# PSUM banks of the row products and the dense jobs as one set of five, given out by a table of expected lifetimes

### What does this kernel compute?

```python
n = layernorm(x)
q, k, v = rope(n @ Wq.T), rope(n @ Wk.T), n @ Wv.T     # 16 heads x 2 x 8; v: 16 heads x 16
o1 = softmax(q1 @ k1.T * scale) @ v                     # per head, 512 x 512 scores
o2 = softmax(q2 @ k2.T * scale) @ v
attn = o1 - lam * o2
attn = attn * rsqrt(mean(attn**2) + eps) * gamma * (1 - LAMBDA_INIT)
x = x + attn @ Wo.T
n = layernorm(x)
x = x + (silu(n @ tern(w1).T) * (n @ tern(w3).T)) @ tern(w2).T
```

### What was edited?

The three banks of `S` and the two of the dense jobs become banks 2 to 6 of one list; `ST` keeps banks 0 and 1. A table made ahead of time walks one iteration's steps in TensorE's order, gives each tile the bank whose expected end is earliest, and marks that bank as held for the tile's entry in `HELD` (in steps); four passes make it repeat from one iteration to the next. TensorE waits for the release of whatever was last on the bank. In the last batch, X2T, A and B take banks by number instead of by the table: X2T the two of `ST`, A and B the five in turn.

```diff
-S_BANKS = [n % 3 for n in range(TILES - 1)] + [1]
...
-BANK = {job[1:]: n % 2 for n, job in enumerate(ORDER)}
+HELD = {"S": 1.0, "ST": 0.9, "OT": 1.5, "MT": 1.4, "X1T": 1.6, "QK": 1.4, "V": 1.4, "AT": 2.5, "OP": 1.5, "X2T": 2.5, "A": 2.5,
+        "B": 1.5, "DN": 1.5}
+POOL_OF = {"ST": (0, 1)}
+SHARED = (2, 3, 4, 5, 6)
+def _banks():
+    free = [0.0] * 7
+    for _ in range(4):
+        bank = {}
+        for t in range(8 * QUADS):
+            k, m = t // 8, t % 8
+            items = ([("S", 16 * ((k + 2) % QUADS) + 2 * m + j) for j in range(2)] + [("ST", 16 * k + 2 * m + j) for j in range(2)]
+                     + [job[1:] for job in JOBS.get(t, ())])
+            for name, n in items:
+                x = min(POOL_OF.get(name, SHARED), key=lambda x: free[x])
+                bank[name, n] = x
+                free[x] = t + HELD[name] + (0.4 * (n % 2) if name in ("S", "ST") else 0)
+        free = [f - 8 * QUADS for f in free]
+    return bank
+BANK = _banks()
...
+        def bank_number(name, n, b):
+            if b == B - 1 and name == "X2T":
+                return n
+            if b == B - 1 and name in ("A", "B"):
+                return 2 + (2 * n + "AB".index(name)) % 5
+            return BANK[name, n]
...
             def take_bank(name, n, b):
...
+                x = bank_number(name, job_slot.get((name, n), n), b)
+                if x in last_on_bank:
+                    used, value = released(*last_on_bank[x])
+                    wait(pe, used, value)
+                last_on_bank[x] = (name, n, b)
+                return banks[x]
...
             def transposed_scores(b, q, m):
...
-                    wait(pe, exp_done, 128 * b + 16 * q + 2 * m + j - 1)
+                    bank = take_bank("ST", 16 * q + 2 * m + j, b)
...
             def scores(b, q, m):
...
-                    n = 16 * q + 2 * m + j
-                    back = next(d for d in range(1, 7) if S_BANKS[(n - d) % TILES] == S_BANKS[n])
-                    wait(pe, s_used, 128 * b + n - back + 1)
+                    bank = take_bank("S", 16 * q + 2 * m + j, b)
```

More of the change, by code:

```diff
@@ L241, in build @@
         wo_raw = late[:, raw_at + EC * 4 * P + EC * E:raw_at + EC * 4 * P + 2 * EC * E].rearrange("p (c e) -> p c e", c=EC)
-        st_bank = [pb(f"st{n}", [P, T], F32) for n in range(2)]
-        s_bank = [pb(f"s{n}", [P, T], F32) for n in range(3)]
+        banks = [pb(f"bank{n}", [P, T], F32) for n in range(7)]
         o_bank = pb("o_bank", [P, T], F32)
-        d_bank = [pb(f"d{n}", [P, T], F32) for n in range(2)]
         ld_x = sem("ld_x")
@@ L311, in rope_count, with released @@
             return ROPE * (b - 1) + 2 + n
-        def job_used(name, n, b):
+        def released(name, n, b):
+            if name == "S":
+                return s_used, TILES * b + n + 1
+            if name == "ST":
+                return exp_done, TILES * b + n + 1
             if name == "OT":
@@ L339, in runs, with job_bank @@
             return att if k < 7 else pre
[L341 to L347, removed]
+        def bank_number(name, n, b):
[4 more added lines that the diff above has]
+            return BANK[name, n]
+        def job_bank(name, n, b):
+            return banks[bank_number(name, n, b)]
         x_v = x.rearrange("b (n p) e -> b p n e", p=P)
@@ L492, in transposed_scores @@
                 for j in range(2):
-                    wait(pe, exp_done, 128 * b + 16 * q + 2 * m + j - 1)
+                    bank = take_bank("ST", 16 * q + 2 * m + j, b)
                     rows = slice(ROWS * (2 * pair + j), ROWS * (2 * pair + j) + ROWS)
-                    pe.matmul(st_bank[j][:, :], k_stack[rows, q, chunk * P:chunk * P + P],
+                    pe.matmul(bank[:, :], k_stack[rows, q, chunk * P:chunk * P + P],
                               q_stack[rows, q, :], start=True, stop=True).then_inc(st_ready, 1)
@@ L502, in scores @@
                 for j in range(2):
-                    n = 16 * q + 2 * m + j
-                    back = next(d for d in range(1, 7) if S_BANKS[(n - d) % TILES] == S_BANKS[n])
-                    wait(pe, s_used, 128 * b + n - back + 1)
+                    bank = take_bank("S", 16 * q + 2 * m + j, b)
                     rows = slice(ROWS * max_slot(m, j), ROWS * max_slot(m, j) + ROWS)
-                    pe.matmul(s_bank[S_BANKS[n]][:, :], q_stack[rows, q, tile * P:tile * P + P],
+                    pe.matmul(bank[:, :], q_stack[rows, q, tile * P:tile * P + P],
                               k_stack[rows, q, :], start=True, stop=True).then_inc(s_ready, 1)
@@ L611, in _ @@
             for c in range(EC):
-                mm = pe.matmul(s_bank[0][:, :], ones[:, :], raw[:, c, :], start=(c == 0), stop=(c == EC - 1))
+                mm = pe.matmul(banks[2][:, :], ones[:, :], raw[:, c, :], start=(c == 0), stop=(c == EC - 1))
             mm.then_inc(qk_sum_ready, 1)
@@ L618, in _ @@
             pe.wait_ge(abs_done, 6)
-            pe.matmul(s_bank[1][:, 0:5], ones[:, :], abs_sums[:, 0:5], start=True, stop=True).then_inc(scale_ready, 1)
+            pe.matmul(banks[3][:, 0:5], ones[:, :], abs_sums[:, 0:5], start=True, stop=True).then_inc(scale_ready, 1)
             pe.wait_ge(vo_split, 2)
@@ L646, in exps @@
                     act.wait_ge(st_ready, 128 * b + 16 * q + n + 1)
-                    act.activation(probs[:, q % 2, chunk, 2 * pair + j, :], st_bank[j][:, :], ACT.Exp,
+                    act.activation(probs[:, q % 2, chunk, 2 * pair + j, :], banks[BANK["ST", 16 * q + n]][:, :], ACT.Exp,
                                    scale=exp_unit).then_inc(exp_done, 1)
@@ L651, in copy_x1T @@
                 act.wait_ge(pre_ready, NPRE * b + PRE_USED["X1T", c] + 1)
-                act.copy(xhT[:, 0, c, :], d_bank[BANK["X1T", c]][:, :]).then_inc(xh_high, 1)
+                act.copy(xhT[:, 0, c, :], banks[BANK["X1T", c]][:, :]).then_inc(xh_high, 1)
             def copy_raw(b, j):
@@ L657, in copy_raw @@
                     act.wait_ge(rope_step, rope_count(b, 0))
-                act.copy(raw[:, j, :], d_bank[BANK["QK", j]][:, :]).then_inc(pre_used, 1)
+                act.copy(raw[:, j, :], banks[BANK["QK", j]][:, :]).then_inc(pre_used, 1)
             def copy_v(b, h):
@@ L663, in copy_v @@
                 act.activation(v_sb[:, b % 2, 2 * h:2 * h + 2, :, 0:VD],
-                               d_bank[BANK["V", h]][:, :].rearrange("p (n h e) -> p n h e", n=2, h=H), ACT.Copy,
+                               banks[BANK["V", h]][:, :].rearrange("p (n h e) -> p n h e", n=2, h=H), ACT.Copy,
                                scale=unscale[:, 0:1]).then_inc(pre_used, 1)
@@ L677, in copy_max_rows @@
                     wait(act, shift_loaded[q % 2], 256 * b)
-                d16 = d_bank[BANK["MT", (q - 1) % 8]][:, :].bitcast(F16)
+                d16 = banks[BANK["MT", (q - 1) % 8]][:, :].bitcast(F16)
                 act.copy(max_rows[:, q % 2, :], d16[0:8, 0:T]).then_inc(mt_used, 1)
@@ L694, in copy_attnT @@
                 act.wait_ge(post_ready, NPOST * b + POST_USED["AT", c] + 1)
-                act.copy(attn_parts[:, 0, c, :], d_bank[BANK["AT", c]][:, :]).then_inc(attn_high, 1)
+                act.copy(attn_parts[:, 0, c, :], banks[BANK["AT", c]][:, :]).then_inc(attn_high, 1)
             def x2_high(b, c):
@@ L776, in row_maxima @@
                     dve.wait_ge(s_ready, 128 * b + 16 * q + 2 * m + j + 1)
-                    dve.tensor_reduce(row_max[:, q % 2, m // 2, max_slot(m, j):max_slot(m, j) + 1], s_bank[S_BANKS[16 * q + 2 * m + j]][:, :], AX.X,
+                    dve.tensor_reduce(row_max[:, q % 2, m // 2, max_slot(m, j):max_slot(m, j) + 1], banks[BANK["S", 16 * q + 2 * m + j]][:, :], AX.X,
                                       ALU.max).then_inc(s_used, 1)
@@ L792, in o_view @@
             def o_view(q):
-                return d_bank[BANK["OT", (q + 2) % 8]][:, :].rearrange("p (n s e) -> p n s e", n=NT, s=4)
+                return banks[BANK["OT", (q + 2) % 8]][:, :].rearrange("p (n s e) -> p n s e", n=NT, s=4)
             def out_recip(b, q):
@@ L819, in xh_low @@
                 dve.wait_ge(xh_high, 2 * b + c + 1)
-                dve.tensor_tensor(xhT[:, 1, c, :], d_bank[BANK["X1T", c]][:, :], xhT[:, 0, c, :],
+                dve.tensor_tensor(xhT[:, 1, c, :], banks[BANK["X1T", c]][:, :], xhT[:, 0, c, :],
                                   ALU.subtract).then_inc(pre_used, 1)
@@ L824, in attn_low @@
                 dve.wait_ge(attn_high, 2 * b + c + 1)
-                dve.tensor_tensor(attn_parts[:, 1, c, :], d_bank[BANK["AT", c]][:, :], attn_parts[:, 0, c, :],
+                dve.tensor_tensor(attn_parts[:, 1, c, :], banks[BANK["AT", c]][:, :], attn_parts[:, 0, c, :],
                                   ALU.subtract).then_inc(post_used, 1)
@@ L833, in residual @@
                 dve.scalar_tensor_tensor(out=x2[:, 2 * h:2 * h + 2, :],
-                                         in0=d_bank[BANK["OP", h]][:, :].rearrange("p (n e) -> p n e", n=2),
```

(9 more changed lines are left out.)

### Where does the old version spend its time?

One profiled execution on the slowest core, in us unless ns is written; L12 is line 12 of the kernel. 1 busy time (PEld: TensorE's weight loads), 2 busy tenths in 40 slices (PEclk: granted clock), 3 DMA queues, 4 the chain that ended last, 5 costly groups with the idle time before them and its releaser, 6 DMA issues. The chain is left out here.

```text
span 1038.9 us, 18247 instructions
## 1 busy us (share of the span) xinstructions
PE 907.7 (87%) x6150; PEld 334.3 (32%) x6150; DVE 874.6 (84%) x1658; ACT 729.9 (70%) x1379; POOL 605.2 (58%) x1110
## 2 busy tenths in 40 slices
PE   4289988889998899989998899989999899989957
PEld 2112222233342333433342333433343333333334
DVE  4997788889988899889988999889987999899224
ACT  2116787778877788678877788678867888778703
POOL 1103854587556855586657854686657855355642
PEclk9656799999999999999999999999999999999978
DMA  5310121102020112002020112002020111000000
GB/s 185 119 44 2 40 75 42 32 32 73 22 62 23 62 52 73 21 32 72 22 83 22 43 52 73 22 32 73 22 82 32 37 48 52 22 3 2 21 21 21
DMA packets 41918, 47.93 MB, mean 46 GB/s; under 512 B 3894, under 2 KB 34402, under 8 KB 41826
## 3 DMA queue, kind: packets, MB, share of 16 engines
q1 hardware_dynamic: 41826, 46.76, 14.1%
HBM read 29.45 MB, written 17.30 MB: 45 GB/s over the span
## 5 line engine op out<-in xcount | busy, mean ns | idle before, releaser
L777 DVE TENSOR_REDUCE row_max<-s 128x1 f32<-128x512 f32 x1024 | 649.4, 682 | 59.3 <-PE s L507 56.2
L647 ACT ACTIVATE probs<-st 128x512 f32<-128x512 f32 x1024 | 556.3, 598 | 150.0 <-PE st L495 143.0
L507 PE MATMUL s<-k_stack,q_stack 32*128 32x512 f16 x1024 | 263.1, 400 | 46.0 <-DVE row_max L777 44.4
L495 PE MATMUL st<-q_stack,k_stack 32*128 32x512 f16 x1024 | 274.2, 394 | 6.7 <-ACT probs L647 0.4
L518 PE MATMUL o_bank<-probs,v_sb 128*17 128x512 f32 x2048 | 277.9, 616 | 0.7 <-ACT o_sb L670 0.7
L507 PEld LDWEIGHTS s<-k_stack,q_stack 32*128 32x128 f16 x1024 | 62.4, 91 | 321.3 <-DVE row_max L777 240.6
L1124 POOL TENSOR_TENSOR o_rms<-o_ms,minus_half 128x8 f32<-128x8 f32 x64 | 106.5, 1663 | 5.0
L1139 POOL TENSOR_TENSOR gT<-x1n,gT 114x512 f16<-114x512 f32 x48 | 55.6, 1158 | 74.4 <-ACT gT L710 74.4
L1105 POOL TENSOR_SCALAR o_mul<-o_scaled,neg_lam 128x128 f32<-128x128 f32 x64 | 39.1, 611 | 99.9 <-DVE o_scaled L803 99.8
L576 PE MATMUL d<-x2T,t 128*114 128x512 f16 x336 | 89.5, 389 | 6.3 <-DVE x2T L840 6.3
L495 PEld LDWEIGHTS st<-q_stack,k_stack 32*128 32x128 f16 x1024 | 70.4, 91 | 69.9 <-ACT probs L647 61.2
(11 more groups left out here) (133 smaller groups left out, 1037.6 us busy)
## 6 DMA issues: line engine op xcount, KB each, us to landing
q_stack<-stack_q SPq DMA_DIRECT2D x64, 128.0 KB, 2.2
k_stack<-stack_k SPq DMA_DIRECT2D x64, 128.0 KB, 2.3
x_pre<-in_x SPq DMA_DIRECT2D x8, 512.0 KB, 4.0
stack_q<-parts SPq DMA_DIRECT2D x8, 512.0 KB, 2.7
stack_k<-parts SPq DMA_DIRECT2D x8, 512.0 KB, 3.2
q_stack<-max_rows SPq DMA_DIRECT2D x256, 2.0 KB
x_res<-in_x SPq DMA_DIRECT2D x8, 512.0 KB, 3.9
out<-x SPq DMA_DIRECT2D x8, 512.0 KB, 2.9
```

Source lines behind the costliest of these rows:

```text
L495: pe.matmul(st_bank[j][:, :], k_stack[rows, q, chunk * P:chunk * P + P], q_stack[rows, q, :], start=True, stop=True).then_inc(st_ready, 1)
L507: pe.matmul(s_bank[S_BANKS[n]][:, :], q_stack[rows, q, tile * P:tile * P + P], k_stack[rows, q, :], start=True, stop=True).then_inc(s_read ...
L647: act.activation(probs[:, q % 2, chunk, 2 * pair + j, :], st_bank[j][:, :], ACT.Exp, scale=exp_unit).then_inc(exp_done, 1)
L777: dve.tensor_reduce(row_max[:, q % 2, m // 2, max_slot(m, j):max_slot(m, j) + 1], s_bank[S_BANKS[16 * q + 2 * m + j]][:, :], AX.X, ALU.max ...
```

### How long did it take before?

| | before |
|---|---|
| median of three runs | 1040.19 us (1038.65 to 1042.39) |
| profiled execution | 1040.77 us, its span 1038.9 us |
| TensorE busy | 907.7 us (87%) |
| VectorE busy | 874.6 us (84%) |
| ScalarE busy | 729.9 us (70%) |
| GpSimd busy | 605.2 us (58%) |
| row maxima, VectorE | 1024 x 682 ns |
| exponentials, ScalarE | 1024 x 598 ns |

### What was expected?

The prediction took TensorE and VectorE, neither full, to hold each other up through three banks. Of 44.4 us of waits 30 would go and half return as gain, 15 us off, giving 1025 us, range 1006 to 1040.

### What happened to the run time?

New time over old: 0.9959, so close to no change.

The changed kernel takes 1036.94 us (1032.10 to 1038.83, 20 runs) against 1040.20 us before (1036.56 to 1043.33, 20 runs): the ratio is 0.9959, 95% interval 0.9947 to 0.9970. It is faster, by 3.3 us in the medians and 0.41% in the ratio, where 15 us had been forecast. The profiled execution has a span of 1032.6 us; VectorE's busy time is the same 874.6 us as before.

The account below looks back on a forecast made before the run.

Parts of the forecast that it names:

- the reduction of 0.64 us against a mean wait of 0.53 us: Row products waiting for row maxima: one reduction of slack, about 0.64 us, covers the mean wait of 0.53 us.
- two thirds of the 44.4 us: TensorE's row products waiting for maxima to free a bank: some two thirds of the waits lose their cause, 30 us.
- five products back where no dense job stands between, else about four: With five shared banks, a row product needs the reduction five or about four products back, instead of three.
- The 44.4 and 56.2 us: TensorE's idle time for row maxima, in 84 waits, and VectorE's for row products, in 85, before the change.
- half of the removed 30 us: Gain from the removed waits of row products: about half of 30 us comes back, 15 us off.
- The reasons it gave: Why only half returns: VectorE then runs at over 92%, and two unchanged transposed-score banks tie TensorE to ScalarE's exponentials.
- TensorE's stall of 1.18 us: A shown stall of TensorE that one reduction of slack, about 0.64 us, would not cover.
- The way to end slower: Products wait behind dense jobs: some 48 jobs add about 0.5 us each, 24 us, giving 1049 us; chance of slower 0.14.

### Why was the prediction right on the waits and wrong on the gain?

**The main cause of the measured outcome.** Two ties (places where TensorE has to wait for another engine) of nearly the same length hold a middle iteration side by side: VectorE's load (about 105 us of work in 115) and the two banks of the transposed products, which ScalarE's exponentials release. The change loosened neither. It gave the row products more room to run ahead of VectorE, so TensorE waited 30.4 us less in that place and the kernel became 3.3 us faster (0.41%). The numbers that show the two ties: the changed kernel takes 1036.9 us; with the row maxima over half of the columns 1012.8; with the transposed products freed of their wait (the exponentials then read a table in SBUF) 1011.8; with both 945.4. One removal alone gives about 25 us, both give 91. The middle iteration goes from 115.4 us to 113.5, 115.2 and 107.1. Much of the whole-kernel gains lies outside the middle. In the profiled executions, up to a mark in iteration 2, in the four middle iterations behind it and after them, the half maxima gave 11.6, 7.5 and 3.1 us, the freed products 13.9, 0.5 and 7.9, and both together 35.6, 32.9 and 21.3, in each part more than the two alone.

**How many waits go: right in the number, partly by luck.** The prediction took the reduction of 0.64 us against a mean wait of 0.53 us and expected two thirds of the 44.4 us, 30 us, to lose their cause. The trace shows 44.4 to 14.0 us, 30.4 less. Setting one reader's time against the mean wait was sound, but the two thirds were worked out from nothing. The table gives less distance than the prediction said (five products back where no dense job stands between, else about four): of the 128 row products of an iteration 4 take the bank of the product five back, 62 of the one four back, 28 of the one three back as before, and 34 that of a dense job. The 44.4 and 56.2 us, which the prediction told of a middle iteration, are totals of the whole run: a middle iteration has 4.0 and 5.7 us of them.

**What a removed wait gives back: wrong, and this is the step that failed.** It put half of the removed 30 us down as gain, 15 us, with no row behind the half. Measured were 3.3 us, about a tenth; in the four middle iterations 14.6 us of these waits went and 2.4 us came of it. The reasons it gave were the right ones: VectorE nearly full, and the banks of the transposed scores unchanged. Only their size was guessed. Two readings of the trace before would have warned of it:

- Was VectorE busy while TensorE waited for it? Yes, in 44.3 of the 44.4 us. At TensorE's stall of 1.18 us that the prediction named, VectorE's stream ran without a gap. With the change TensorE passed that place 0.9 us sooner and VectorE's next reductions started at the same distance as before, to 0.01 us. VectorE's 56.2 us of waiting for row products, which is what a VectorE-bound stretch can win, fell by only 6.9.
- What is the next thing TensorE waits for in its order? The transposed product comes right behind the row product. By TensorE's idle time it waited 0.4 us in all before, where the row product's wait covered it, and 17.3 us after: 16.9 of the 30.4 us came back in that row. By its weight loads it had waited 61.2 us already, and then 98.6. All other rows together gave back the rest: TensorE's idle time was 131.2 us before and 133.6 after. Taking away every bank wait of the row products in the old layout brought 12 us of 44.4, with 15.9 us in the same place.

The Trainium skill (PSUM — Partial Sum Buffer, section "Engine vs sequencer instructions") says that matmuls start and complete in program order. This trace agrees: in the kernel before, the transposed products behind the held row product started with it at 517.05 us, and ScalarE had stood idle 1.10 us for them.

**The way to end slower: its mechanism came, at a small price.** The prediction feared 24 us of stalls of products behind dense jobs, if these hold their banks longer than the table allows. Products do now wait behind dense jobs, 6.1 us for a copied row of maxima and 1.8 us for the scaled heads, and dense jobs behind reductions, 2.6 + 1.2 + 1.2 = 5.0 us. Against that, a wait of 7.6 us of a transposing dense job for that same copy is gone. That is nothing like 24 us: a gate projection really held its bank for about two steps, and the table had allowed it 2.5.

**What the banks are worth.** The same change of layout is worth 3.3 us as it stands, 11.0 us when the transposed products are freed (1022.8 against 1011.8 us), and nothing when VectorE's reductions are halved (1012.6 against 1012.8 us). That fits the two ties: more banks help TensorE run ahead of a loaded VectorE, as far as the exponentials let it. The runs leave two things open. Which part of freeing the transposed products counts, the bank or the nearness to ScalarE: the freed products leave both, and a third bank for them, taken from the five, was not tried. And what holds the middle iteration when neither row nor transposed products wait for a bank: it still took 113.7 us at full load, with VectorE busy 103.7 of them and TensorE standing 5.0 us at one dense job for GpSimd, and no run took that wait away.

### What carries over to other kernels?

A wait is worth its length only if the engine waited for is not itself the pace, and if the next instruction in order would not wait just as long. So look at the releasing engine at the times of the waits and behind them, and read the second wait in the queue, before turning a column of waits into a gain. That VectorE was busy in 44.3 of the 44.4 us is no surprise with all of its banks full; more banks pay where the releasing engine runs dry afterwards, and here VectorE's gaps for row products in a middle iteration went from 5.7 to 4.8 us. When easing one tie and then another each bring little, try both at once: 25, 24 and together 91 us, or 0.2, 1.9 and together 8.3 us in a middle iteration, is the mark of two ties in parallel.

### What did the runs show of the hardware that was not expected?

- Half the columns is far from half the time: a row maximum over 256 of 512 columns took 417 against 682 ns, an exponential 383 against 598 ns. By an estimate from these two sizes each, some 150 and 170 ns do not shrink.
- An exponential of 128 x 512 read from SBUF took 618 to 623 ns on the mean of a run against 598 from PSUM. With the transposed products freed in this way in the changed kernel, the exponentials kept ScalarE busy for 576.5 instead of 556.1 us, and yet the kernel became 25 us faster.
- A small VectorE operation on the maxima (128 x 16) took 0.16 us at one place and 1.07 us at another, where a GpSimd operation of 1.15 us began 0.12 us before it and ended 0.04 us before its end; seen in the traces of both layouts, not tested. Both, from the timeline of the kernel after:

```profile
498.22 0.16 DVE L804 SCALAR_TENSOR_TENSOR max_parts<-row_max,max_parts 128x16 f16<-128x16 f32 x1
...
511.22 1.15 POOL L1155 TENSOR_TENSOR gT<-x1n,gT 114x512 f16<-114x512 f32 x1 [2.42 <-ACT gT L726]
511.34 1.07 DVE L804 SCALAR_TENSOR_TENSOR max_parts<-row_max,max_parts 128x16 f16<-128x16 f32 x1
```
